# Two transformer layers with mixtures of experts on eight cores: another order of refills, splits and constants in the first experts, and maxima by half a batch entry in both attentions

## The chip, the cores and the metric

The program runs on the 8 cores of one Trainium2 chip. Each core has two of the 16 batch entries (256 tokens of width 256) and reads all of the weights; the cores exchange nothing. The metric is the time of the slowest core in device microseconds, as the median of several runs. Engines are named as in the profile: PE (matmul), PEld (weight load), DVE (VectorE), ACT (ScalarE), POOL (GpSimd), SP (SyncE, which issues the loads).

## The reference

`x` has shape (16, 128, 256). Four sublayers follow each other, each on a layer-normalised `x`, scaled by the tanh of a gate and added to `x`:

```
x = x + tanh(g_xattn[0]) * depool(layernorm(x), ctx)        # 256x256 projection, decay scan over the context
x = x + tanh(g_ffn[0])   * experts0(layernorm(x))           # 8 experts, top 2, hidden 1024, silu-gated
x = x + tanh(g_xattn[1]) * cross_attention(layernorm(x))    # 16 heads of 64, 128 keys and one null key, output norm
x = x + tanh(g_ffn[1])   * latent_layer(layernorm(x))       # 16 heads of 8, then 8 experts, top 2, hidden 512, gelu
# experts0: h = xf W0[e] + b0[e];  g = silu(xf W1[e] + b1[e]);  y = (h*g) W2[e] + b2[e];  out = sum_e combine[e] * y
```

All experts are computed for all tokens and weighted with `combine`.

## The kernel before

**Precision.** Every float32 weight is split into two bfloat16 parts, a high one (`Stream.high`, on ACT, two instructions of 128x1024) and a low one (`Stream.low`, the difference to the float32 source: four instructions of 128x512 on POOL, or one of 128x2048 on DVE where `on_vector` says so). A product takes three matmul passes: high by high, high by low, low by high.

**The stream.** The large weights come as 38 chunks of 1 MB in fixed order: chunk 0 holds half of the cross attention's key weights, 1 to 3 expert 0 (W1, W0, W2), 4 the other half of the keys (`KEYS[1]`), then three chunks for each of experts 1 to 7 (5 to 25), 26 and 27 values, 28 Q, 29 OUT, and 30 to 37 the eight experts of the last sublayer. The float32 data land in four raw places; chunks 4 and 5 land in two lent places, which are the split slots 6 and 7, so chunk 6 can't be split until chunk 4's low part is made. Chunk i (from 6 on) goes to place (i-6) mod 4, and `Stream.load` on SP waits until the chunk that was there is split. SP works in order, so a wait there holds all later loads, small ones too.

**The first experts.** The work of 8 experts is 32 pairs n of 128-row blocks (four pairs for an expert). On PE, `up(n)` has 12 matmuls for the gate (into bank GB) and 12 for the up product (bank UB), and `down(n-2)` 12 more, all of 128x256: 3.93 us for a pair at the full clock. The up product of pair n needs the low part of the hidden values of pair n-2 (`s_lo`, L1004 on DVE, tile g_e_hg). The other engines follow in a loop over n written out by hand: ACT does `high(n-1)` (L988), `activate(n)` (L982) and then splits one chunk (L205); DVE does `low(n-1)` (L1004), `multiply(n)` (L998, two instructions), then pieces of the gate, low parts of chunks (L210) and `collect` (L1017); POOL makes low parts (L210), with constants between them. In round 7 DVE makes the gate's weights (`two_weights`, L826 to L832), which PE turns behind `down(6)` (`gate0.turn_weights`, L852). In round 12 DVE makes the constants of the cross attention, the latent attention and the second gate in one go (L1272 to L1280, L1484 to L1486, L742 and L744).

**The attentions.** Banks 0 to 3 hold the scores of batch entry 0, banks 4 to 7 those of entry 1; a half is two of these banks. PE computes scores; DVE takes maxima over keys (`largest`, L1300; in the latent attention L1642) and makes the negated maxima; PE turns them (L1180, L1551), ACT copies them to nmxT (L1248, L1610), and PE computes the scores again in turned form with the maxima added by a further matmul (`turned_scores`: L1193 and L1196; L1561 and L1563). ACT takes exponentials, two instructions for a bank (L1259, L1260; L1616, L1617), one for bank 3 of the cross attention, whose copy DVE makes. DVE makes the low part (L1325, L1654), PE multiplies with the values. In the cross attention POOL, in order, multiplies the null key's share with its value (`null_values`, L1123, once ACT has made `null_share`, L1252) for entry 0 and 1, makes the low part of chunk 33 (L210) and then divides the outputs of entry 0 (L1129), which PE turns next (L1226). `keep_clock` (L128) is filler: matmuls of 128x512 on ones whose result nobody reads.

## Time and profile before

| | |
|---|---|
| time, median of 3 runs | 293.77 us (293.23 to 296.44) |
| profiled execution | 292.48 us; span of its slowest core (core 3) 290.8 us |
| spans of the 8 cores | 286.5 to 290.8 us |
| PE busy on core 3 | 269.4 us (93%) |
| DVE, ACT, POOL busy | 186.8, 187.8, 169.0 us (64%, 65%, 58%) |
| DMA | 42.66 MB, mean 147 GB/s |

The span runs from the first to the last instruction on a core; the execution's time is 1.7 us more than the longest span. A timeline row gives start, duration, engine and line, operation, tiles out<-in, count of instructions, and in brackets the idle time before it with what ended it. First experts: about 25 to 167 us of core 3's span; cross attention: 181 to 219; latent attention: 216 to 239; last experts: 242 to the end.

### The profile page before, as it was taken

Reading aid. Unit: us, or ns where it says so; the run is one execution under the profiler, and the core shown is the slowest. Engines: PE = TensorE matmul, PEld = TensorE weight load, DVE = VectorE, ACT = ScalarE, POOL = GpSimd, SP = SyncE. Lnnn points to the kernel's source line nnn. Section 1 sums busy time; section 2 is a strip of 40 time slices with the busy share of each in tenths; the row PEclk is TensorE's granted clock in tenths of the full one; section 3 lists DMA queues with packets and bytes.
Section 4 is the critical chain, followed back from the end, with each engine's and each line's share of the span. In section 5 each row is a group of like instructions: output and inputs, shape, how many; then the busy total and the mean of one; then the engine's idle time right before and its main releaser. Section 6 shows DMA issues by size and latency. Waiting matters only on the chain. (4 is left out here: it accounts for less than half of the span.)

```text
span 290.8 us, 6687 instructions; the slowest of 8 cores (286.5 to 290.8 us)
## 1 busy us (share of the span) xinstructions
PE 269.4 (93%) x2723; PEld 221.7 (76%) x2723; DVE 186.8 (64%) x363; ACT 187.8 (65%) x326; POOL 169.0 (58%) x177
## 2 busy tenths in 40 slices
PE   5897999998898799999999999999999789999993
PEld 1675888886687688888888865867777567888882
DVE  3767635999569947465663736688788843764343
ACT  2579767981877568585868567778516846973550
POOL 3009797699789997969599534839445000560000
PEclk9999999999999799999999999999999957999999
DMA  6899597669996486748767570440300000000001
GB/s 163 216 334 210 185 281 231 202 117 281 288 296 241 149 291 169 265 148 219 219 189 246 158 276 2 147 147 22 127 2 0 6 0 0 2 3 0 2 0 37
DMA packets 24971, 42.66 MB, mean 147 GB/s; under 512 B 1842, under 2 KB 17260, under 8 KB 24940
## 3 DMA queue, kind: packets, MB, share of 16 engines
q1 hardware_dynamic: 24784, 42.10, 48.5%
q8 instruction: 21, 0.34, 0.5%
q10 hardware_dynamic: 156, 0.13, 0.1%
q14 instruction: 10, 0.08, 0.1%
HBM read 41.97 MB, written 0.26 MB: 145 GB/s over the span
## 5 line engine op out<-in xcount | busy, mean ns | idle before, releaser
L210 POOL TENSOR_TENSOR g_ws_split<-g_ws_raw,g_ws_split 128x512 bf16<-128x512 f32 x104 | 131.4, 1298 | 77.9 <-ACT g_ws_split L205 62.0
L945 PE MATMUL banks<-g_sh_zt,g_ws_split 128*128 128x256 bf16 x960 | 114.5, 275 | 7.3 <-DVE g_e_hg L1004 5.2
L945 PEld LDWEIGHTS banks<-g_sh_zt,g_ws_split 128*128 128x128 bf16 x960 | 93.8, 99 | 21.0 <-DVE g_e_hg L1004 5.9
L205 ACT ACTIVATE g_ws_split<-g_ws_raw 128x1024 bf16<-128x1024 f32 x72 | 71.9, 1053 | 13.7 <-DMA g_ws_raw<-in_L_ffn_W 11.0
L962 PE MATMUL banks<-g_ws_split,g_e_hg 128*128 128x256 bf16 x576 | 71.0, 275 | 0.1
L962 PEld LDWEIGHTS banks<-g_ws_split,g_e_hg 128*128 128x128 bf16 x576 | 56.8, 99 | 7.7 <-DVE g_kv_kt L587 0.4
L1004 DVE TENSOR_TENSOR g_e_hg<-banks,g_e_hg 128x512 bf16<-128x512 f32 x48 | 33.0, 688 | 41.6 <-ACT g_e_hg L988 41.5
L998 DVE SCALAR_TENSOR_TENSOR banks<-banks,g_eb_col,g_e_acted 128x256 f32<-128x256 f32 x64 | 28.1, 485 | 23.9 <-PE banks L945 23.9
L982 ACT ACTIVATE g_e_acted<-banks,g_eb_col 128x256 f32<-128x256 f32 x64 | 26.8, 472 | 15.9 <-PE banks L945 15.9
L988 ACT ACTIVATE g_e_hg<-banks 128x512 bf16<-128x512 f32 x48 | 28.5, 595 | 12.8 <-DVE banks L998 12.3
L210 DVE TENSOR_TENSOR g_ws_split<-g_ws_raw,g_ws_split 128x2048 bf16<-128x2048 f32 (+1 forms) x11 | 25.4, 2306 | 0.5 <-ACT g_ws_split L205 0.5
L984 ACT ACTIVATE banks<-banks,g_eb_col 128x256 f32<-128x256 f32 x32 | 13.0, 444 | 13.1 <-PE banks L945 13.1
L128 PE MATMUL banks<-g_sh_ones 128*128 128x512 bf16 x45 | 14.7, 444 | 3.8 <-POOL dp_tri L322 2.9
L1017 DVE SCALAR_TENSOR_TENSOR g_sh_x<-banks,g_g_cw,g_sh_x 128x256 f32<-128x256 f32 x32 | 14.0, 475 | 4.4 <-PE banks L962 4.4
L122 ACT ACT_TABLE_LOAD x9 | 11.5, 1283 | 2.6 <-issue 2.4
L558 PE MATMUL banks<-kx_ctxT,g_ws_split 128*128 128x256 bf16 x96 | 11.2, 273 | 0.0
L210 POOL TENSOR_TENSOR g_ws_split<-g_ws_split 128x512 bf16<-128x512 f32 x8 | 10.1, 1307 | 1.6 <-ACT g_ws_split L205 1.6
L575 PE MATMUL banks<-g_ws_split,kx_ctxT 128*128 128x512 bf16 x48 | 10.9, 379 | 0.0
L558 PEld LDWEIGHTS banks<-kx_ctxT,g_ws_split 128*128 128x128 bf16 x96 | 9.3, 98 | 1.4 <-DVE kx_ctxT L539 0.2
L128 PEld LDWEIGHTS banks<-g_sh_ones 128*128 128x128 bf16 x45 | 4.6, 113 | 6.9 <-POOL dp_tri L322 2.9
L575 PEld LDWEIGHTS banks<-g_ws_split,kx_ctxT 128*128 128x128 bf16 x48 | 4.7, 98 | 5.0
L1123 POOL TENSOR_TENSOR g_xa_o<-g_xa_pn,g_xa_nv 128x1024 f32<-128x1024 f32 x2 | 3.9, 1934 | 5.7 <-ACT g_xa_pn L1252 5.7
(264 smaller groups left out, 301.0 us busy)
## 6 DMA issues: line engine op xcount, KB each, us to landing
g_ws_raw<-in_L_ffn_W SPq DMA_DIRECT2D x23, 1024.0 KB, 9.3
g_ws_raw<-in_L_ffn_w SPq DMA_DIRECT2D x16, 512.0 KB, 4.5
g_ws_raw<-in_L_xattn_Wkv SPq DMA_DIRECT2D x3, 1024.0 KB, 8.2
g_ws_split<-in_L_xattn_Wkv SPq DMA_DIRECT2D x1, 1024.0 KB, 20.3
g_ws_split<-in_L_ffn_W SPq DMA_DIRECT2D x1, 1024.0 KB, 17.9
g_ws_raw<-in_L_xattn_Wq SPq DMA_DIRECT2D x1, 1024.0 KB, 6.2
g_ws_raw<-in_L_xattn_Wout SPq DMA_DIRECT2D x1, 1024.0 KB, 5.3
dp_ctx<-in_ctx SPq DMA_DIRECT2D x1, 512.0 KB, 4.8
```

The lines of the kernel that those rows point to most:

```text
L128: pe.matmul(self.ps[:, bank, :], self.ones[:, 0:P], self.ones[:, :], start=True, stop=True)
L205: act.activation(self.split[:, i % self.SPLIT, 0, cols], self.source(i)[:, cols], ACT.Copy).then_inc(self.s_high, 1)
L210: low = eng.tensor_tensor(self.split[:, i % self.SPLIT, 1, cols], self.source(i)[:, cols], self.split[:, i % self.SPLIT, 0, cols], ALU.sub ...
L558: mm = pe.matmul(self.S.ps[:, bank, (m % 2) * T:(m % 2 + 1) * T], self.stream.part(Stream.KEYS[i], wp, 2)[:, j, m * P:m * P + P], self.ctx ...
L575: mm = pe.matmul(self.S.ps[:, self.VBANKS[q], :], self.ctxT[:, ap, k, b * P:b * P + P], self.stream.part(Stream.VALUES + k // 2, wp, 2)[:, ...
L945: mm = pe.matmul(self.S.ps[:, bank, i * T:(i + 1) * T], self.in_weights(which, wp)[:, k, m * P:m * P + P], self.S.zt[:, ap, k, :], start=( ...
L962: mm = pe.matmul(self.out(e, b), self.hg[:, n % self.SLOTS, ap, i * T + b * P:i * T + (b + 1) * P], self.down_weights(weights, wp)[:, m, : ...
L982: act.activation(dst, src, ACT.Silu, bias=self.bcol[:, 0, col:col + 1]).then_inc(self.s_act, 1)
L988: act.activation(self.hg[:, n % self.SLOTS, 0, :], self.product_bank(n), ACT.Copy).then_inc(self.s_hi, 1)
L998: dve.scalar_tensor_tensor(out=self.product_bank(n)[:, cols], in0=self.product_bank(n)[:, cols], scalar=self.bcol[:, 1, col:col + 1], in1= ...
L1004: dve.tensor_tensor(self.hg[:, n % self.SLOTS, 1, :], self.product_bank(n), self.hg[:, n % self.SLOTS, 0, :], ALU.subtract).then_inc(self. ...
L1017: dve.scalar_tensor_tensor(out=S.x[:, b, :], in0=self.out(e, b), scalar=self.gate.cw[:, b, e:e + 1], in1=S.x[:, b, :], op0=ALU.mult, op1=A ...
```

## The change

In the stream and the first experts:

- Chunks 6, 7, 8, 9 go to places 1, 2, 0, 3 instead of 0, 1, 2, 3, and repeat so.
- Chunk 4's low part is made on DVE (one instruction) instead of POOL (four).
- ACT splits chunks 11 to 24 one or two rounds later than before (table TURN, which has the round for each of chunks 3 to 30); the rest stay. On DVE the low part of a chunk comes one round behind its split, and stands ahead of the gate's pieces of that round instead of behind them.
- The latent attention's weights are loaded in three portions behind chunks 14, 15 and 16 (before: all behind chunk 13); the cross attention's small rows behind 18 and the second gate's behind 19 (before: both behind 11).
- POOL makes the latent attention's constants one batch of chunks earlier, ahead of chunk 11; DVE makes the latent constants in round 19, the cross ones in 21, the second gate's in 23.
- Chunk 1's two high instructions on ACT stand before and behind the second root, both ahead of the normalised tokens' high part.

In both attentions negated maxima, turning, copy and turned scores go by halves (two banks) instead of by batch entries; `nmx` and `nmxT` have a part for each half and are shared by both attentions; exponentials are ordered by single banks; eleven filler matmuls are taken out of the cross and latent stretches (7 fillers in four calls become 2 in one, and 10 in four become 4 in two). POOL makes chunk 35's low part behind the last latent maxima instead of behind the second norm.

```diff
@@ Stream
+    REFILL = (1, 2, 0, 3)
     def on_vector(self, i):
-        return i == self.OUT or any(i == self.expert(e)[2] for e in range(E))
+        return i in (self.KEYS[1], self.OUT) or any(i == self.expert(e)[2] for e in range(E))
     def place(self, i):
-        return i if i < len(self.places) else (i - len(self.places)) % self.RAW
+        return i if i < len(self.places) else self.REFILL[(i - len(self.places)) % self.RAW]
@@ load
-            before = i - (len(self.places) if i < len(self.places) + self.RAW else self.RAW)
+            before = self.place(i) if i < len(self.places) + self.RAW else i - self.RAW
@@ Cross (Latent alike)
-    def turn_maxima(self, pe, b):
-        pe.wait_ge(self.s_nmx, b + 1)
-        pe.transpose(self.S.ps[:, 4 * b + 3, 0:P], self.nmx[:, b, :], self.S.ident[:, :]).then_inc(self.s_nmxt, 1)
+    def turn_maxima(self, pe, b, half):
+        pe.wait_ge(self.s_nmx, 2 * b + half + 1)
+        pe.transpose(self.S.ps[:, 4 * b + 2 * half + 1, 0:P], self.nmx[:, b, half, :], self.S.ident[:, :]).then_inc(self.s_nmxt, 1)
@@ sync
-                if i == AHEAD + 4:
+                if i in range(AHEAD + 7, AHEAD + 10):
+                    la.load(sp, i - AHEAD - 7)
+                if i == AHEAD + 11:
                     cross.load(sp)
+                if i == AHEAD + 12:
                     gate1.load(sp)
-                if i == AHEAD + 6:
-                    la.load(sp)
@@ scalar
+        TURN = (0, 1, 2, 2, 3, 4, 5, 6, 8, 9, 10, 12, 13, 14, 15, 16, 17, 18, 20, 21, 22, 23, 24, 25, 26, 28, 29, 30)
+        split_at = lambda i: TURN[i - Stream.FFN0 - 2]
-                if n < 3:
-                    split(Stream.FFN0 + 2 + n)
-                if 2 <= n < 4 * PER - 1:
-                    split(Stream.KEYS[1] + n)
-                elif n >= 4 * PER and n < N0 and mp < 3:
-                    split(batch(e)[mp])
+                for i in range(Stream.FFN0 + 2, REST):
+                    if split_at(i) == n:
+                        split(i)
@@ tensor, cross attention
             cross.null_scores(pe, 0)
-            for half in range(2):
-                cross.scores(pe, 0, half)
+            cross.scores(pe, 0, 0)
             cross.null_scores(pe, 1)
-            for half in range(2):
-                cross.scores(pe, 1, half)
-            cross.turn_maxima(pe, 0)
-            S.keep_clock(pe, 0, 2)
-            for half in range(2):
-                cross.turned_scores(pe, 0, half)
-            pe.wait_ge(cross.s_mx, 3)
-            S.keep_clock(pe, 4, 3)
-            cross.turn_maxima(pe, 1)
-            S.keep_clock(pe, 4, 2)
+            cross.scores(pe, 0, 1)
+            cross.turn_maxima(pe, 0, 0)
+            cross.scores(pe, 1, 0)
+            cross.turned_scores(pe, 0, 0)
+            cross.turn_maxima(pe, 0, 1)
+            cross.scores(pe, 1, 1)
+            cross.turn_maxima(pe, 1, 0)
+            cross.turned_scores(pe, 0, 1)
             cross.turned_scores(pe, 1, 0)
+            cross.turn_maxima(pe, 1, 1)
+            S.keep_clock(pe, 6, 2)
             cross.values(pe, 0, 0)
@@ tensor, latent attention
             S.keep_clock(pe, 3, 2)
             la.scores(pe, 0)
-            la.project(pe, 1)
+            la.project(pe, 1, 0)
+            la.turn_maxima(pe, 0, 0)
+            la.project(pe, 1, 1)
+            la.project_values(pe, 1)
+            la.turned_scores(pe, 0, 0)
+            la.turn_maxima(pe, 0, 1)
+            la.turned_scores(pe, 0, 1)
+            la.scores(pe, 1)
+            la.turn_maxima(pe, 1, 0)
             S.keep_clock(pe, 4, 2)
-            la.turn_maxima(pe, 0)
-            S.keep_clock(pe, 4, 2)
-            la.turned_scores(pe, 0, 0)
-            la.scores(pe, 1)
-            la.turned_scores(pe, 0, 1)
-            pe.wait_ge(la.s_mx, 1)
-            S.keep_clock(pe, 4, 4)
-            la.turn_maxima(pe, 1)
-            S.keep_clock(pe, 4, 2)
-            for half in range(2):
-                la.turned_scores(pe, 1, half)
+            la.turned_scores(pe, 1, 0)
+            la.turn_maxima(pe, 1, 1)
+            S.keep_clock(pe, 6, 2)
+            la.turned_scores(pe, 1, 1)
@@ gpsimd
-            pool.wait_ge(n2.s_lo, NT)
+            pool.wait_ge(la.s_nmx, 2 * NT)
```

How the order moves, at three places. DVE in round 7 of the first experts, before (L998: multiply(7); L826 to L832: the gate's weights; L210: low part of chunk 10; L1004: low(7)):

```order
L998 SCALAR_TENSOR_TENSOR banks<-banks,g_eb_col,g_e_acted 128x256 x2
L826 TENSOR_SCALAR g_g_scale<-g_sh_gates 128x1
L828 TENSOR_SCALAR g_g_val<-g_g_top,g_g_scale 128x2
L829 TENSOR_SCALAR g_g_val<-g_g_top,g_g_scale 128x2
L830 TENSOR_TENSOR g_g_pr<-g_g_best,g_g_val 128x16
L831 TENSOR_TENSOR g_g_rest<-g_g_second,g_g_val 128x16
L832 TENSOR_TENSOR g_g_cw<-g_g_rest,g_g_pr 128x16
L210 TENSOR_TENSOR g_ws_split<-g_ws_raw,g_ws_split 128x2048
L1004 TENSOR_TENSOR g_e_hg<-banks,g_e_hg 128x512
```

The same place on DVE in the changed kernel (line numbers are one higher):

```order
L999 SCALAR_TENSOR_TENSOR banks<-banks,g_eb_col,g_e_acted 128x256 x2
L211 TENSOR_TENSOR g_ws_split<-g_ws_raw,g_ws_split 128x2048
L827 TENSOR_SCALAR g_g_scale<-g_sh_gates 128x1
L829 TENSOR_SCALAR g_g_val<-g_g_top,g_g_scale 128x2
L830 TENSOR_SCALAR g_g_val<-g_g_top,g_g_scale 128x2
L831 TENSOR_TENSOR g_g_pr<-g_g_best,g_g_val 128x16
L832 TENSOR_TENSOR g_g_rest<-g_g_second,g_g_val 128x16
L833 TENSOR_TENSOR g_g_cw<-g_g_rest,g_g_pr 128x16
L1005 TENSOR_TENSOR g_e_hg<-banks,g_e_hg 128x512
```

The low part of chunk 10 has moved ahead of the six small instructions that make g_g_cw.

DVE in round 12, before (the end of the constants: cross attention, latent attention, second gate, then low(12)):

```order
L1279 TENSOR_SCALAR g_xa_lns<-g_xa_lns,g_sh_gates 128x256
L1280 TENSOR_SCALAR g_xa_lnb<-g_xa_lnb,g_sh_gates 128x256
L1484 TENSOR_SCALAR g_la_low_i<-g_la_low_i 128x1 x2
L1485 CAST g_la_low_rows<-g_la_low_i 128x2
L1486 TENSOR_SCALAR g_la_low_rows<-g_la_low_rows 128x2
L742 CAST g_g_w<-g_g_wraw 128x16
L744 TENSOR_TENSOR g_g_w<-g_g_wraw,g_g_w 128x16
L1004 TENSOR_TENSOR g_e_hg<-banks,g_e_hg 128x512
```

DVE in rounds 19 to 21 of the changed kernel:

```order
L999 SCALAR_TENSOR_TENSOR banks<-banks,g_eb_col,g_e_acted 128x256 x2
L1483 TENSOR_SCALAR g_la_low_i<-g_la_low_i 128x1 x2
L1484 CAST g_la_low_rows<-g_la_low_i 128x2
L1485 TENSOR_SCALAR g_la_low_rows<-g_la_low_rows 128x2
L1005 TENSOR_TENSOR g_e_hg<-banks,g_e_hg 128x512
L999 SCALAR_TENSOR_TENSOR banks<-banks,g_eb_col,g_e_acted 128x256 x2
L1005 TENSOR_TENSOR g_e_hg<-banks,g_e_hg 128x512
L999 SCALAR_TENSOR_TENSOR banks<-banks,g_eb_col,g_e_acted 128x256 x2
L1272 MEMSET g_xa_nkb 128x2
L1275 CAST g_xa_nkb<-g_xa_nk 64x1
L1276 TENSOR_TENSOR g_xa_nkb<-g_xa_nk,g_xa_nkb 64x1
```

The latent constants and the cross constants now have two rounds between them, and the second gate's (L743, L745) follow two rounds later.

ACT in the cross attention, before (L1248: copy of turned maxima; L1252: null share; L1259 and L1260: exponentials of a bank):

```order
L1248 ACTIVATE g_xa_nmxT<-banks 128x128
L1252 ACTIVATE g_xa_pn<-g_xa_dn 128x16
L1259 ACTIVATE g_xa_pt<-banks 128x512
L1260 ACTIVATE banks<-banks 128x512
L1259 ACTIVATE g_xa_pt<-banks 128x512
L1260 ACTIVATE banks<-banks 128x512
L1248 ACTIVATE g_xa_nmxT<-banks 128x128
L1252 ACTIVATE g_xa_pn<-g_xa_dn 128x16
L1259 ACTIVATE g_xa_pt<-banks 128x512
L1260 ACTIVATE banks<-banks 128x512 x2
```

The same place on ACT in the changed kernel:

```order
L1249 ACTIVATE g_xa_nmxT<-banks 128x128
L1259 ACTIVATE g_xa_pt<-banks 128x512
L1260 ACTIVATE banks<-banks 128x512
L1249 ACTIVATE g_xa_nmxT<-banks 128x128
L1259 ACTIVATE g_xa_pt<-banks 128x512
L1260 ACTIVATE banks<-banks 128x512
L1253 ACTIVATE g_xa_pn<-g_xa_dn 128x16
L1259 ACTIVATE g_xa_pt<-banks 128x512
L1260 ACTIVATE banks<-banks 128x512
L1249 ACTIVATE g_xa_nmxT<-banks 128x128
L1260 ACTIVATE banks<-banks 128x512
L1249 ACTIVATE g_xa_nmxT<-banks 128x128
```

There are four copies for two; the third null-share row (L1253 of entry 1) follows the fourth copy, behind the exponentials of all of entry 0, where it stood behind its first half.

## Rows read from the trace of the kernel before

**Rows 1.** Span and mean granted TensorE clock of the slowest core

```profile
core 3: 290.8 us, clock 0.977
```

**Rows 2.** Waits of PE, core 3: us in total, times, longest us

```profile
PE banks L945 <- DVE g_e_hg L1004: 5.2, 4, 2.8
```

**Rows 3.** Timeline of PE, core 3, first experts: start, us, engine, line, operation, [idle<-releaser]

```profile
28.84 6.71 PE L945 MATMUL banks<-g_sh_zt,g_ws_split 128*128 128x256 bf16 x60 [1.71 <-POOL g_ws_split L210]
...
67.86 0.38 PE L852 MATMUL banks<-g_sh_ident,g_g_cw 128*8 128x128 f32 x2
...
70.66 1.49 PE L945 MATMUL banks<-g_sh_zt,g_ws_split 128*128 128x256 bf16 x12 [1.11 <-DVE g_e_hg L1004]
...
96.12 2.26 PE L945 MATMUL banks<-g_sh_zt,g_ws_split 128*128 128x256 bf16 x12 [2.81 <-DVE g_e_hg L1004]
98.17 2.41 PE L962 MATMUL banks<-g_ws_split,g_e_hg 128*128 128x256 bf16 x12
...
167.22 2.75 PE L575 MATMUL banks<-g_ws_split,kx_ctxT 128*128 128x512 bf16 x12
```

**Rows 4.** Two stretches of core 3: PE, PEld, DVE, ACT, POOL busy, PEclk, DMA, GB/s

```profile
96.66:100.07 3.41, 3.41 (x18) 2.44 (x17) 3.41 (x3) 3.19 (x5) 3.41 (x3) 0.50 0.58 201
...
233.19:243.43 10.24, 8.86 (x77) 6.15 (x74) 4.47 (x11) 3.65 (x9) 0.00 (x0) 0.50 0.00 0
```

**Rows 5.** Timeline of ACT, core 3, first experts

```profile
72.33 2.00 ACT L205 ACTIVATE g_ws_split<-g_ws_raw 128x1024 bf16<-128x1024 f32 x2 [6.08 <-DMA g_ws_raw<-in_L_ffn_W]
```

**Rows 6.** Landing times of stream loads issued in 60 to 68, then 112 to 130

```profile
DMA to landing us min/median/max: 11.0/11.8/12.6
...
DMA to landing us min/median/max: 5.3/5.3/5.7
```

**Rows 7.** Timeline of DVE, core 3, first experts

```profile
63.43 0.87 DVE L998 SCALAR_TENSOR_TENSOR banks<-banks,g_eb_col,g_e_acted 128x256 f32<-128x256 f32 x2
...
66.78 1.02 DVE L832 TENSOR_TENSOR g_g_cw<-g_g_rest,g_g_pr 128x16 f32<-128x16 f32 x1
67.72 2.28 DVE L210 TENSOR_TENSOR g_ws_split<-g_ws_raw,g_ws_split 128x2048 bf16<-128x2048 f32 x1
69.93 0.68 DVE L1004 TENSOR_TENSOR g_e_hg<-banks,g_e_hg 128x512 bf16<-128x512 f32 x1
...
89.11 0.06 DVE L1272 MEMSET g_xa_nkb<- 128x2 uint32 x1
...
93.10 0.33 DVE L1484 TENSOR_SCALAR g_la_low_i<-g_la_low_i 128x1 int32<-128x1 int32 x2
...
94.94 0.52 DVE L744 TENSOR_TENSOR g_g_w<-g_g_wraw,g_g_w 128x16 bf16<-128x16 f32 x1
```

**Rows 8.** Timeline of PE, core 1, first experts

```profile
94.04 2.54 PE L945 MATMUL banks<-g_sh_zt,g_ws_split 128*128 128x256 bf16 x12 [2.08 <-DVE g_e_hg L1004]
...
165.15 1.03 PE L575 MATMUL banks<-g_ws_split,kx_ctxT 128*128 128x512 bf16 x4
```

**Rows 9.** Timeline of ACT, core 3, cross attention

```profile
191.18 0.28 ACT L1248 ACTIVATE g_xa_nmxT<-banks 128x128 bf16<-128x128 f32 x1 [0.72 <-PE banks L1180]
...
192.62 0.60 ACT L1259 ACTIVATE g_xa_pt<-banks 128x512 bf16<-128x512 f32 x1 [1.06 <-PE banks L1196]
```

**Rows 10.** Timeline of POOL, core 3, cross attention

```profile
195.35 1.94 POOL L1123 TENSOR_TENSOR g_xa_o<-g_xa_pn,g_xa_nv 128x1024 f32<-128x1024 f32 x1 [1.78 <-ACT g_xa_pn L1252]
197.24 4.51 POOL L210 TENSOR_TENSOR g_ws_split<-g_ws_raw,g_ws_split 128x512 bf16<-128x512 f32 x4
201.71 2.08 POOL L1129 TENSOR_TENSOR g_xa_o<-g_xa_o,g_xa_rsum 128x512 f32<-128x512 f32 x2
```

**Rows 11.** Timeline of PE, core 3, cross attention

```profile
203.94 1.07 PE L1226 MATMUL banks<-g_sh_ident,g_xa_o 128*128 128x128 f32 x8
```

**Rows 12.** Timeline of ACT, core 3, latent attention

```profile
225.86 0.60 ACT L1616 ACTIVATE g_xa_pt<-banks 128x512 bf16<-128x512 f32 x1 [0.44 <-PE banks L1561]
...
230.86 0.60 ACT L1616 ACTIVATE g_xa_pt<-banks 128x512 bf16<-128x512 f32 x1 [0.71 <-PE banks L1561]
```

210 lines of the change are left out of this document (111 added, 99 removed).

## The prediction

> **What bounds the kernel now.** I read the views in this order. The list of cores comes first: core 3 sets the time with 290.8 us [rows 1]. Then PE's waits and timeline: in the first experts PE runs 12-matmul blocks back to back, so what it does not do there is lost for good. On core 3, up to the values (first row of L575, 167.22), it waits 1.71 us for POOL and four times for DVE's low part, 5.2 in all: 1.11, 2.81, and 1.3 for the other two, near 75 and 85 us. Behind the 2.81 the blocks take 2.26 and 2.41 us where 1.49 is usual [rows 2, 3]. The stretch view says why: PE's granted clock is 0.50 (1.2 instead of 2.4 GHz) from 96.66 to 100.07, right behind that idle time [rows 4].
>
> Next, what made them. ACT and DVE show two causes. First, ACT works in order and stood 6.08 us at a split whose chunk had not landed [rows 5]; the stream loads issued at 60 to 68 us, among the small loads of the cross attention, second gate and latent attention, took 11.0 to 12.6 us to land, those at 112 to 130 took 5.3 [rows 6]. Behind the blocked split stand `high` of the hidden values, then DVE's low part, then PE's up product: the 1.3. Second, lumps on DVE between `multiply(n)` and `low(n)`: 89.11 to 95.46 in round 12, the constants, for the 2.81; and the gate's weights plus chunk 10's low part, until 70.61, in round 7, for the 1.11 [rows 7, 3].
>
> In the attentions PE waits for short round trips PE, DVE, PE, ACT, PE, and at the end ACT's exponentials are the chain. PE runs at half clock from 233.19 to 243.43 [rows 4].
>
> **The change part by part.**
>
> *First experts, waits removed.* Chunks 11, 12, ... have no small loads ahead of them until chunk 14, are wanted a round later, and chunk 12's load is issued when SP would otherwise issue the cross attention's rows. At 5.3 us for a load, chunk 12, issued near 59, is there at 64 and is split near 70: no wait. The later splits leave POOL little: chunk 12's low part is wanted about 12 us after its split starts, and POOL has 3.8 us of constants and two low parts of 4.5 us [rows 10] in that time; I see 1.5 to 2 us to spare. So the 1.3 goes. The constants' lump of 6.35 us becomes about 0.8, 4.0 (89.11 to 93.10) and 1.5 in three rounds [rows 7]. How much lump is free? In round 7 `multiply` ended at 64.3, `low(7)` at 70.61, and PE had needed it at 70.66 - 1.11 = 69.55, so some 5.3 us from multiply to the end of low, less 0.7 for low itself, gives 4.6. The 4.0 fits, but pushes the next round, which has a low part of 2.28 and a `collect`: 0.2 us lost at most. So 2.81 goes, and with it the half clock: (2.26 - 1.49) + (2.41 - 1.49) = 1.7 us [rows 3]. Sum on core 3: 1.3 + 2.81 + 1.7 = 5.8; its values would start at 161.4. Core 1 had 2.08 idle and a slow block behind it too (2.54), so about the same 1.7 [rows 8]: 165.15 - 3.8 = 161.4. So both gain to the same place, and core 1 does not hold the time back. I take 5.6, with 0.2 for the new lump.
>
> *The 1.71* ends with POOL's first half of chunk 2's low part [rows 3]. ACT delivers that chunk some 1 us earlier, but POOL has chunk 1's half ahead of it, which starts when the tokens are normalised as before: a gain of 0 to 0.3, taken as 0.
>
> *Round 7.* The order rows show chunk 10's low part (2.28) moving ahead of the instructions that make g_g_cw. PE turns g_g_cw behind down(6), and before it did so at 67.86, just as the last of them ended at 67.80 [rows 3, 7]. With unchanged durations g_g_cw comes at 70.1: PE stands 2.2 us there instead of 1.11 later, since low(7) is then hidden: a loss of 1.1. From the other side: these instructions are 128x2 and 128x16; L832 took 1.02 us beside POOL's low part, and small ones like the latent constants take 0.33 for two [rows 7]. POOL has constants there now, so all six may end at 68.4: PE stands 0.6, a gain of 0.6. I take 0, ends -0.6 and +1.1.
>
> The row shows 1.02 us for 128x16 elements [rows 7]. By the Trainium skill (SBUF — State Buffer, "SBUF: two separate sides") a DVE instruction with two SBUF inputs and a GpSimd one that reads SBUF exclude each other, and the loser waits the whole instruction. Memsets do not read, so by that rule most of POOL's constants would let DVE pass, and the forecast would be 288.6 instead of 289.1.
>
> *Chunk 4 on DVE* costs DVE 2.28 in round 1, where DVE stands idle soon after, and ends ACT's wait for it; PE's row in that time is dense but for the waits named, so it is worth nothing to PE [rows 2]. The refill order starts two loads earlier, while the lent chunks are still landing: nothing for PE either.
>
> *Cross attention.* One half's turned scores take PE 1.06 us, a copy 0.28 [rows 9]. The first turned half can start when its own maxima are there, so the first exponential starts about 0.8 earlier than 192.62. But the copies hang in ACT's row: the maxima of (1,0) are copied behind the exponentials of bank 2, PE then needs 1.06 for turned (1,0) and 0.2 to turn (1,1), and ACT, with only half an exponential pair (0.5) between, stands about 0.8 before it can copy (1,1). Two more copies cost 0.35. So the last exponential is 0.3 to 0.6 later than before, and DVE's low parts behind it too. The null share of entry 1 has moved behind that fourth copy, from 195.3 to about 197.2. On POOL it is the start of `null_values(1)` (1.94), low part (4.51), division (2.08), in order [rows 10]; before, these ended at 203.79, and PE's turning, which needs the first, started at 203.94 [rows 11]. Now the first division ends at 197.3 + 1.94 + 4.51 + 1.05 = 204.8: about 0.9 late. I take +0.9; ends -0.8 (the early start carried through) and +1.6 (both divisions late).
>
> *Latent attention.* The maxima's first half lets ACT start at about 225.1 instead of 225.86. The second entry's start was 230.86 [rows 12]; its first half now needs maxima of half the size but stands behind eight exponentials and two copies from 225.1 on, so 229.5 + 0.3 (copy) + 0.65 (turned half) = 230.4. One more copy: the last exponential is 0.3 earlier. Ends -0.9 and +0.3. Moving POOL's chunk 35 away is included; its user is expert 5, 30 us later.
>
> *Half clock.* PE has eleven fillers fewer, and new gaps of 1 to 1.4 us while ACT works. The stretch at 0.50 is there anyway; it may begin earlier on a core, by as much as the first one lasted (3.41) [rows 4], where a turned half then takes 0.65 more. I add 0.3; ends 0 and 1.7, what such a stretch cost at 96.66.
>
> **Sum.** -5.6 + 0 + 0.9 - 0.3 + 0.3 = -4.7. Against the profiled execution: 292.48 - 4.7 = 287.8. The median of the runs is 293.77, 1.3 above that execution; from there it is 289.1, which I forecast.
>
> **The rivals.**
>
> - *A, the halves pay too.* For it: both first exponentials start earlier. Against: ACT's order and POOL's queue. Both at their good ends: -5.6 - 0.6 - 0.8 - 0.9 = -7.9, so 285.9.
> - *B, given back.* Round 7 at +1.1, POOL's divisions at +1.6, half clock at +1.7: -5.6 + 1.1 + 1.6 - 0.3 + 1.7 = -1.5, so 292.3. For it: each is an in-order queue or an idle time that the order rows show.
> - *C, the wait moves with the small loads.* The cross attention's rows now stand between chunks 18 and 19. If 19, issued when POOL frees its place (near 96), lands after 12.6 us as its like did [rows 6], ACT stands until 108.4 where some 106.3 would do: 2.1 idle and 1.7 for the clock give back 3.8: -0.9, so 292.9. Against it: then only 0.4 MB of small loads surround it, not 1 MB.
> - *D, slower.* PE loses its clock in the cross attention. Idle time of 2.08 and 2.81 was followed by slow blocks on both cores shown [rows 3, 8]. The new gap is 1.4. If it sufficed and the level stayed until PE is dense again, work from 194 to 228, at 2.41 for 1.49 us, would add up to 10: with the gains some 298. It turns the sign once the low level covers more than about 12 us of such work, at (2.41 - 1.49) / 2.41 lost in each.
>
> By the Trainium skill (TensorE: Matmul & The Clock Gate, "What's actually happening") the slow level is the default and activity releases it. That speaks against taking fillers out, and is the ground of D; the drop behind the 2.81 us agrees.
>
> **How the numbers follow.** Chances: forecast 0.55, A 0.20, B 0.11, C 0.09, D 0.05. A measurement of this kernel tells about 1% from no change: 290.8 and 296.7. Forecast and A are below 290.8 but for the forecast's upper tail (0.05) and B's lower one (0.02): faster 0.72. B, C and that tail: same 0.23. Slower 0.05. The range 285.5 to 292.5 leaves out D, C's upper part and A's lower part. The forecast's own range is 287.5 to 291.
>
> **What the profile would show.** Right: no PE idle time above 0.5 us between 72 and 160 and no 0.50 there; values near 161.4 on all cores; PE waiting for g_g_cw instead of g_e_hg near 68; ACT idle 0.8 before the fourth copy; PE's turning of outputs released by POOL's division, some 37.5 + 0.9 us behind the values' start. Wrong: ACT waiting for a DMA near 103, PE waiting for POOL's low parts near 81, or a granted clock of 0.50 between 100 and 225.

## The result, and the profile after

The changed kernel is slower: the four runs of it are 300.04, 300.64, 311.96 and 312.5 us (median 306.3), against 294.01 for the kernel before. The two longer ones are left out of the comparison, since a pair of cores had a granted clock near 0.87 in them. The ratio of the others is 1.018, with a 95% interval of 1.011 to 1.025; whether the loss is over 2% stays open. Forecast were 289.1 us, and 285.5 to 292.5 as the range.

The profiled execution took 300.64 us, 8.2 more than the one before. The list of cores, which answers to [rows 1]:

```profile
core 1: 285.9 us, clock 0.976
core 2: 290.3 us, clock 0.971
core 3: 286.3 us, clock 0.970
core 4: 298.5 us, clock 0.954
```

The other four end at 286.4 to 288.0. So six cores stand at 285.9 to 288.0 (before, all eight: 286.5 to 290.8), one at 290.3, and one, core 4, sets the time.

**Core 4.** What its PE waited for (us in total, times, longest), beside [rows 2]:

```profile
PE banks L946 <- DVE g_e_hg L1005: 8.8, 3, 8.1
...
PE banks L946 <- POOL g_ws_split L211: 1.7, 1, 1.7
...
PE banks L853 <- DVE g_g_cw L833: 1.2, 1, 1.2
```

The kind of wait that the change was to remove has one case of 8.1 us. Its place on PE's timeline, core 4:

```profile
139.87 2.72 PE L946 MATMUL banks<-g_sh_zt,g_ws_split 128*128 128x256 bf16 x12 [8.12 <-DVE g_e_hg L1005]
142.38 2.77 PE L963 MATMUL banks<-g_ws_split,g_e_hg 128*128 128x256 bf16 x12
```

Behind the idle time the 12-matmul blocks take 2.72 and 2.77 us where 1.49 is usual. DVE's timeline there, core 4, says what made `g_e_hg` late:

```profile
124.77 0.83 DVE L1280 TENSOR_SCALAR g_xa_lnb<-g_xa_lnb,g_sh_gates 128x256 f32<-128x256 f32 x1
...
126.13 0.87 DVE L999 SCALAR_TENSOR_TENSOR banks<-banks,g_eb_col,g_e_acted 128x256 f32<-128x256 f32 x2
126.91 11.43 DVE L211 TENSOR_TENSOR g_ws_split<-g_ws_raw,g_ws_split 128x2048 bf16<-128x2048 f32 x1
138.26 0.86 DVE L1018 SCALAR_TENSOR_TENSOR g_sh_x<-banks,g_g_cw,g_sh_x 128x256 f32<-128x256 f32 x2
```

The low part of chunk 22, an instruction that takes 2.28 us in [rows 7], took 11.43. POOL in the same time, core 4:

```profile
126.15 1.14 POOL L1475 TENSOR_TENSOR g_la_brow<-lw_braw,g_la_brow 1x512 bf16<-1x512 f32 x1
127.25 8.93 POOL L211 TENSOR_TENSOR g_ws_split<-g_ws_raw,g_ws_split 128x512 bf16<-128x512 f32 x8
136.14 2.66 POOL L1473 CAST g_la_brow<-lw_braw 1x512 bf16<-1x512 f32 x1
```

POOL ran eight subtractions of 1.12 us each without a pause, and DVE's one came through only behind the eighth: 136.14 + 2.2 is its end, 138.34. The cast that POOL had next took 2.66 us where it takes 0.60 elsewhere, so it stood while DVE worked. I call this the lockout, and a core that has it a hit core. The constants of the cross attention (L1280 is their last row) stand right ahead on DVE. On core 1, the same instructions in the same order, first DVE, then POOL:

```profile
125.80 3.28 DVE L211 TENSOR_TENSOR g_ws_split<-g_ws_raw,g_ws_split 128x2048 bf16<-128x2048 f32 x1
```

```profile
125.72 1.14 POOL L1475 TENSOR_TENSOR g_la_brow<-lw_braw,g_la_brow 1x512 bf16<-1x512 f32 x1
126.83 11.08 POOL L211 TENSOR_TENSOR g_ws_split<-g_ws_raw,g_ws_split 128x512 bf16<-128x512 f32 x8
```

Here DVE got in at the first change of instruction on POOL and was done in 3.28; POOL's eight took 11.08, 2.2 more, which nobody waits for. So one order of instructions has two outcomes, and they differ by 8 us on DVE. What differs ahead of it is the moment. DVE's instruction on core 4 starts 0.76 us behind the start of POOL's small subtraction (126.91 for 126.15), on core 1 0.08 us (125.80 for 125.72), and 0.08 on five more cores, which all took 3.28. Core 2, the eighth, took 2.28: its POOL stood for ACT ahead of the run.

```profile
130.27 10.94 POOL L211 TENSOR_TENSOR g_ws_split<-g_ws_raw,g_ws_split 128x512 bf16<-128x512 f32 x8 [0.42 <-ACT g_ws_split L206]
```

Of the 28 core spans in its four runs that are not of a pair at 0.87, 10 are 295.5 or more, and 18 lie between 285.4 and 290.3. Only one of the ten has a trace; I read the others as the same event by their spans, which stand apart by almost 6 us. With eight cores and the slowest counting, nearly every run has one.

In the kernel before, core 1's POOL stood for ACT ahead of its three runs of eight behind 105 us; the middle one:

```profile
126.24 10.40 POOL L210 TENSOR_TENSOR g_ws_split<-g_ws_raw,g_ws_split 128x512 bf16<-128x512 f32 x8 [2.45 <-ACT g_ws_split L205]
```

All eight cores of the kernel before stood 2.12 to 2.47 us there; in the changed kernel only core 2 did. A pause is not the only way in, though: in the kernel before, DVE's low parts near 67 and near 94 to 97 us met POOL's subtractions without one, and took 2.28 and 3.03 to 3.17 us on all eight cores.

The price of it, in the stretch view (columns as in [rows 4]), core 4 and then two stretches of core 3, which was not hit:

```profile
135.34:145.58 10.24, 5.71 (x28) 3.96 (x28) 7.89 (x12) 3.70 (x6) 5.26 (x5) 0.50 0.43 87
```

```profile
96.66:100.07 3.41, 3.41 (x34) 3.06 (x32) 3.24 (x4) 2.70 (x5) 3.33 (x2) 1.00 0.99 124
...
222.02:239.09 17.07, 15.19 (x176) 10.22 (x175) 10.23 (x20) 8.33 (x20) 4.50 (x4) 0.50 0.01 1
```

8.12 idle, and 5.71 of work at half clock, of which half (2.9) is lost: 11.0 us. Core 4's values start at 172.77; on six others at 160.5 to 161.7. On core 3 the stretch that had 0.50 in [rows 4] has 1.00 now: that part of the forecast came.

**Core 3, first experts.** PE's timeline, against [rows 3]:

```profile
28.21 1.03 PE L946 MATMUL banks<-g_sh_zt,g_ws_split 128*128 128x256 bf16 x8 [1.72 <-POOL g_ws_split L211]
...
68.28 0.38 PE L853 MATMUL banks<-g_sh_ident,g_g_cw 128*8 128x128 f32 x2 [1.21 <-DVE g_g_cw L833]
...
160.52 1.67 PE L576 MATMUL banks<-g_ws_split,kx_ctxT 128*128 128x512 bf16 x7
```

Values start at 160.52, forecast 161.4, before 167.22. The 1.7 for POOL is as it was; round 7 has 1.21 for `g_g_cw` in place of 1.11 for `g_e_hg`. DVE there, against [rows 7]: two of the six small instructions take about 1 us beside POOL, as one did before. The row of POOL is the second of three memsets, which it ran from 66.77 to 67.65, just while L830 stood.

```profile
63.39 2.28 DVE L211 TENSOR_TENSOR g_ws_split<-g_ws_raw,g_ws_split 128x2048 bf16<-128x2048 f32 x1
...
65.77 1.08 DVE L829 TENSOR_SCALAR g_g_val<-g_g_top,g_g_scale 128x2 f32<-128x2 f32 x1
66.76 0.94 DVE L830 TENSOR_SCALAR g_g_val<-g_g_top,g_g_scale 128x2 f32<-128x2 f32 x1
```

```profile
67.04 0.33 POOL L1438 MEMSET g_la_v<- 128x288 bf16 x1
```

**Core 2** shows the late chunk of rival C. Chunk 19's load was issued at 94.96, behind the cross attention's rows, and landed 15.6 us later. ACT's timeline, against [rows 5], and PE's:

```profile
110.60 2.00 ACT L206 ACTIVATE g_ws_split<-g_ws_raw 128x1024 bf16<-128x1024 f32 x2 [7.01 <-DMA g_ws_raw<-in_L_ffn_W]
```

```profile
113.87 2.74 PE L946 MATMUL banks<-g_sh_zt,g_ws_split 128*128 128x256 bf16 x12 [3.29 <-DVE g_e_hg L1005]
116.40 1.86 PE L963 MATMUL banks<-g_ws_split,g_e_hg 128*128 128x256 bf16 x12
```

Its values start at 165.26 and it ends at 290.3. On core 3 the same load landed by 106.05.

**Attentions, core 3.** From the start of the values to the end it took 125.8 us; before, 123.6. ACT, against [rows 9, 12]:

```profile
185.09 0.60 ACT L1259 ACTIVATE g_xa_pt<-banks 128x512 bf16<-128x512 f32 x1 [1.16 <-PE banks L1197]
...
190.23 0.28 ACT L1249 ACTIVATE g_xa_nmxT<-banks 128x128 bf16<-128x128 f32 x1 [0.93 <-PE banks L1181]
...
219.87 0.60 ACT L1615 ACTIVATE g_xa_pt<-banks 128x512 bf16<-128x512 f32 x1
...
225.77 0.60 ACT L1615 ACTIVATE g_xa_pt<-banks 128x512 bf16<-128x512 f32 x1 [1.46 <-PE banks L1561]
```

POOL, against [rows 10], and PE, against [rows 11]:

```profile
190.69 1.94 POOL L1124 TENSOR_TENSOR g_xa_o<-g_xa_pn,g_xa_nv 128x1024 f32<-128x1024 f32 x1 [1.22 <-ACT g_xa_pn L1253]
...
197.04 2.08 POOL L1130 TENSOR_TENSOR g_xa_o<-g_xa_o,g_xa_rsum 128x512 f32<-128x512 f32 x2
```

```profile
198.40 1.43 PE L1227 MATMUL banks<-g_sh_ident,g_xa_o 128*128 128x128 f32 x8
...
203.47 1.21 PE L1227 MATMUL banks<-g_sh_ident,g_xa_o 128*128 128x128 f32 x8 [0.15 <-POOL g_xa_o L1130]
```

Reckoned from the start of the values, the first exponential is 0.83 earlier (24.57 for 25.40), the fourth copy waits 0.93, and the turning of outputs begins at 37.88 (before 36.72). In the latent attention the two entries' exponentials start at 59.35 and 65.25 (before 58.64 and 63.64).

### The profile page after: what moved, and what is told of

It is laid out like the page before. It is cut to its first block, busy times and chain, and to the rows that moved or that the text cites. A ratio compares the mean times of both kernels' runs of the same rounds, so it can differ in the third digit from the quotient of the medians.

```text
span 298.5 us, 6679 instructions; the slowest of 8 cores (285.9 to 298.5 us)
## 1 busy us (share of the span) xinstructions
PE 271.9 (91%) x2716; PEld 223.4 (75%) x2716; DVE 198.2 (66%) x368; ACT 188.6 (63%) x330; POOL 162.9 (55%) x172
## 4 chain that ended last, share of the span: by engine, by line
PE 58%; DVE 13%; POOL 9%; issue 7%; ACT 7%; DMA 4%; DVEq 0%; POOLq 0%; SPq 0%
PE banks L946 22%; PE banks L963 14%; POOL g_ws_split L211 6%; DMA g_ws_raw<-in_L_ffn_W 4%; PE banks L576 3%; ACT g_ws_split L206 3%; DVE g_ws_split L211 2%; DVE banks L999 2%; PE banks L559 2%; PE banks L1145 2%; PE banks L1522 1%; PE banks L128 1%; DVE g_e_hg L1005 1%; POOL g_xa_o L1130 1%; PE banks L412 1%
## 5 line engine op out<-in xcount | busy, mean ns | idle before, releaser
L211 POOL TENSOR_TENSOR g_ws_split<-g_ws_raw,g_ws_split 128x512 bf16<-128x512 f32 x104 | 124.2, 1230 | 87.8 <-ACT g_ws_split L206 43.9
L211 DVE TENSOR_TENSOR g_ws_split<-g_ws_raw,g_ws_split 128x2048 bf16<-128x2048 f32 (+1 forms) x11 | 33.6, 3058 | 0.0
L128 PE MATMUL banks<-g_sh_ones 128*128 128x512 bf16 x34 | 12.6, 494 | 2.9 <-POOL dp_tri L323 2.9
L1475 POOL TENSOR_TENSOR g_la_wqk<-lw_wraw,g_la_wqk 128x512 bf16<-128x512 f32 x4 | 8.5, 2120 | 0.3
L128 PEld LDWEIGHTS banks<-g_sh_ones 128*128 128x128 bf16 x34 | 3.9, 124 | 5.4 <-POOL dp_tri L323 2.9
```

The lines of the kernel that those rows point to most:

```text
L128: pe.matmul(self.ps[:, bank, :], self.ones[:, 0:P], self.ones[:, :], start=True, stop=True)
L211: low = eng.tensor_tensor(self.split[:, i % self.SPLIT, 1, cols], self.source(i)[:, cols], self.split[:, i % self.SPLIT, 0, cols], ALU.sub ...
```

## The experiments

**Which half of the change is it?** One kernel has the new first experts and the old attentions, the other the reverse.

*stream_only*: the hunks of the stream, loads, splits and constants; both attentions, and POOL's place for chunk 35, as before.

> The changed stream and first experts, with both attentions as before. Theory 1 (the loss comes from DVE's low part of chunk 22 waiting for a run of POOL's): cores that are not hit end some 2.6 us earlier than in the changed kernel, with spans of 283 to 285 us; hit cores end 11 us later, at 295; one to five of the eight are hit in a run, so the time is about 297 us, 1.01 of before. Theory 2 (the attentions' new order makes the loss): no core is hit, and the time is 287 to 289 us, 0.98 of before.

*attn_only*: the rest of the change on the old first experts.

> The kernel before with the changed attentions alone. Theory 1: no core shows a DVE low part over 4 us in the first experts; from the values to the last matmul it takes 2.6 us more, so 296.5 us, 1.009 of before. Theory 2 (the attentions' order makes the loss of 6 us or more): 300 us, 1.02 of before. My prediction's terms for the attentions say +0.9: 294.7 us, 1.003.

Measured: stream_only 310.77 us, ratio 1.056 (1.049 to 1.064); attn_only 299.79, ratio 1.015 (1.008 to 1.022). Both halves cost, in different ways.

stream_only shows something that neither the kernel before nor the changed one had shown much. The cores of its profile:

```profile
core 0: 308.1 us, clock 0.882
core 1: 308.3 us, clock 0.878
core 2: 285.2 us, clock 0.982
```

Core 0 in the stretch view:

```profile
73.47:233.33 159.86, 158.79 (x1468) 125.25 (x1473) 93.69 (x167) 94.92 (x156) 106.56 (x92) 0.81 0.52 158
```

For 160 us a pair of cores (0 and 1, and 4 and 5) has a granted clock of 0.81, and PE has no idle time in which to make good. By their mean clock (under 0.9) this happened to 17 of 24 pairs in its runs, to none of 44 in the kernel before timed beside it, and, in later timings, to 1 of 52 and 3 of 56 pairs of the kernel before; the changed kernel has it on 2 of 16 pairs. Of the 14 cores not touched by it two are at 297.3 and 297.7, so the lockout occurs with the old attentions too. The other twelve have a median span of 285.2; the old kernel's cores have 288.3: the new first experts are worth about 3 us to a core that nothing disturbs.

attn_only has no 0.81 and no lockout. Its core median is 291.3, 3.0 above before. What lies above that in 299.79 I put down to the old first experts: in its profile core 0, the slowest, has PE waiting 6.40 us at 81.07, behind an ACT that stood 11.65 for a chunk, the like of [rows 5]. No other run of it has a trace, so that the same made the longest cores there (up to 298.3) is not shown.

**What decides the lockout?** First, the changed kernel again beside the variants.

*after_again*: no edit.

> The changed kernel unchanged, beside the three others, for the spans of its cores on this chip. In the measured runs of the change 10 of 28 cores with an undisturbed clock took 296 to 298.6 us, the others 285.4 to 290.3. If the lockout of DVE by POOL in round 22 makes the difference, hit cores show the low part of chunk 22 at 11.4 us with DVE's request 0.76 us behind the start of POOL's piece, the others 3.28 us with 0.08 us.

Measured: 9 of 34 cores with an undisturbed clock are at 295.5 or above (10 of 28 before); its five times are 292.14 to 313.39, three of them over 312 with a pair at a mean clock near 0.87. The lockout belongs to the kernel, not to a chip. In its trace two cores are hit, with 11.41 and 11.43 us, and DVE's instruction starts 0.77 and 0.76 us into POOL's small subtraction; on the other six it starts 0.07 to 0.08 us into it and takes 3.27 to 3.28, as was expected. The traces of stream_only (above) and fillers (below) fit: two at 0.76 and 0.77 hit, six at 0.07 to 0.08 not.

*late_request*: DVE asks later for chunk 22's low part.

```diff
+                if n == 22:
+                    for i, w in enumerate((HALF, 32)):
+                        dve.tensor_reduce(late[:, i:i + 1], S.ones[:, 0:w], AX.X, ALU.max)
                 while mine and n >= low_at(mine[0]):
                     W.low(dve, mine.pop(0))
```

> The changed kernel with two short reductions on DVE (some 0.69 us together, bf16 ones from SBUF, result unused) ahead of chunk 22's low part in round 22. Theory 1 (what decides is when DVE asks within POOL's piece: 0.08 us behind its start gets the next boundary, 0.76 us behind it is locked out until POOL's run of eight pieces is over): nearly all cores with an undisturbed clock ask at 0.7 to 0.8 us and show 11.4 us; spans of 296 to 299 us on six or more of eight. Theory 2 (the moment within the piece is not what decides): no more hit cores than in the changed kernel, one to five of eight, and a request at 0.76 us that gets in at the next boundary.

Measured: 301.44 us, ratio 1.025 (1.018 to 1.033), 10 of 30 cores hit. DVE and POOL on core 0 (hit) and core 1 (not hit):

```profile
128.44 10.75 DVE L211 TENSOR_TENSOR g_ws_split<-g_ws_raw,g_ws_split 128x2048 bf16<-128x2048 f32 x1
```

```profile
128.10 3.38 POOL L211 TENSOR_TENSOR g_ws_split<-g_ws_raw,g_ws_split 128x512 bf16<-128x512 f32 x3
```

```profile
126.79 2.59 DVE L211 TENSOR_TENSOR g_ws_split<-g_ws_raw,g_ws_split 128x2048 bf16<-128x2048 f32 x1
```

```profile
126.02 1.14 POOL L1475 TENSOR_TENSOR g_la_brow<-lw_braw,g_la_brow 1x512 bf16<-1x512 f32 x1
127.13 3.26 POOL L211 TENSOR_TENSOR g_ws_split<-g_ws_raw,g_ws_split 128x512 bf16<-128x512 f32 x1
```

Core 0 asked 0.34 us into POOL's first subtraction and was locked out; core 1 asked 0.34 ahead of the run, 0.77 into the small subtraction, and got in. But core 4 of the changed kernel had asked at just that point (126.91, for 126.15 and 127.25 on POOL) and was locked out. So the moment of the request alone doesn't decide it; something else must count too. All five traced cores of late_request that asked 0.76 or 0.77 us into the small subtraction got in, and all five of the changed kernel and fillers that asked there were locked out.

What sets the moment can be followed one step back in the traces. Over after, after_again, fillers, late_request and stream_only, on cores with an undisturbed clock, the seven locked out had ACT standing 3.69 to 5.40 us for chunk 19; the ones that got in without a pause of POOL's had stood 3.42 or less. Two stood longer, 7.01 and 8.37; there POOL paused ahead of its run, and DVE got in. This is a reading of the traces; no run changed the landing of chunk 19 alone.

*pause*: the pieces of each of POOL's low parts have a one-element memset between them, at the places where DVE was expected to get in.

```diff
@@ low_part
+            if at > first:
+                eng.memset(self.pause[:, 4 * i + at // width:4 * i + at // width + 1], 0.0)
```

> The changed kernel with a memset of one element a partition on POOL between the pieces of each low part (three for a chunk, some 0.1 us each). Theory 1 (DVE is locked out by a run of POOL's subtractions and gets in where another kind of instruction stands): no DVE low part over 3.5 us; POOL is 0.3 us later for each chunk, which its waits hide; no core at 297 to 298.5 us, the slowest at 287 to 290 us. Theory 2 (POOL's run doesn't matter): one to five cores of each run at 297 to 298.5 us, as in the changed kernel.

Measured beside the kernel before, at a time when one die (cores 4 to 7) had a lower clock in all runs of both: 305.82 us beside 304.6. These times are set by that die, so the cores of die 0 are what can be compared: their median span is 293.9 for 292.4 before, and 13 of 44 are at 297.0 or above (one before). So it is no gain. DVE and POOL on core 0:

```profile
157.63 8.82 DVE L214 TENSOR_TENSOR g_ws_split<-g_ws_raw,g_ws_split 128x2048 bf16<-128x2048 f32 x1
```

```profile
158.53 0.09 POOL L213 MEMSET g_ws_pause<- 128x1 bf16 x1
158.58 2.26 POOL L214 TENSOR_TENSOR g_ws_split<-g_ws_raw,g_ws_split 128x512 bf16<-128x512 f32 x2
```

DVE stood through the memsets as well, and other cores and chunks show 7.68, 7.10 and 4.24; the 4.24 ended when POOL stood for ACT. An instruction on POOL that writes one element is no opening. This one failed as a remedy; I had thought that it would be one. It shows one thing more. The 8.82 (also on core 3) and the 7.68 stand at 158 to 160 us, at the low part of another chunk, with no constants on DVE in the three rounds ahead; at that place the changed kernel's POOL stood for ACT (0.25 to 1.58 us on seven cores). So a lockout needs no constants ahead of it.

*cross_consts_20* and, the same kernel again on another chip, *cross_consts_20b*: DVE makes the cross attention's constants in round 20, so that they don't stand in the round ahead of chunk 22's low part.

```diff
-                if n == 5 * PER + 1:
+                if n == 5 * PER:
                     cross.consts_dve(dve)
```

> The changed kernel with DVE's constants of the cross attention in round 20 instead of 21, so that chunk 22's low part in round 22 comes at the time that PE's and ACT's work sets, and no longer behind a late low part of the hidden values. Theory 1 (the phase between DVE's request and POOL's pieces decides): the meeting of round 22 moves by some tenths of a microsecond against POOL's pieces; either no core is hit there and the slowest core is at 287 to 290 us, 290 us in all, or the hits turn up in other cores, but not with the same frequency (10 of 28 undisturbed cores before). Theory 2 (the hit has nothing to do with the lump in round 21): one to five cores in each run at 297 to 298.5 us, time 300 us.

> The kernel of cross_consts_20 again, on another chip. Theory 1 (the loss is the lockout that the constants of round 21 bring about): on cores with an undisturbed clock spans of 285 to 291 us, none at 296 to 299, no low part of DVE's over 4 us; the time is 290 to 291 us, 0.985 to 0.99 of before. Theory 2 (a chance of that chip): one to five hit cores in each run.

Measured: no core locked out. In the first, timed together with pause, 0 of 32 cores of die 0 are at 295.5 or above (spans 286.6 to 293.2, median 289.65, the kernel before 292.4 there); in the second 0 of 70, and 292.53 us for 295.9 before, ratio 0.990 (0.987 to 0.994), with one of 36 pairs at 0.81. DVE and POOL of cross_consts_20b, core 1:

```profile
126.45 2.57 DVE L211 TENSOR_TENSOR g_ws_split<-g_ws_raw,g_ws_split 128x2048 bf16<-128x2048 f32 x1
```

```profile
125.73 1.14 POOL L1475 TENSOR_TENSOR g_la_brow<-lw_braw,g_la_brow 1x512 bf16<-1x512 f32 x1
127.73 2.32 POOL L211 TENSOR_TENSOR g_ws_split<-g_ws_raw,g_ws_split 128x512 bf16<-128x512 f32 x1 [0.86 <-ACT g_ws_split L206]
```

With one number changed the whole change is faster than the kernel before. POOL now stands 0.86 for ACT ahead of its run, as it did before the change. This shows that the constants in round 21 are a condition of the lockout in round 22. The traces show how the meeting moved: on all 40 cores of the five traces with the constants in round 20, either POOL stood for ACT ahead of its run (0.84 us or more, 28 cores), or DVE asked some 0.28 us into POOL's one-row cast, ahead of the small subtraction, and got in at the cast's end (12 cores).

**Does the lockout occur by itself?** Four kernels with nothing but the two (their output is zeros, none of the layers is computed): DVE makes 128x2048 subtractions of two SBUF tiles at many moments of a run of POOL's 128x512 subtractions.

*meeting*: the plain meeting. *meeting2*: DVE's delay made in PSUM instead of by a memset to SBUF. *meeting3*: with ACT's copies, one-row pieces and semaphores between. *meeting4*: with the cross constants ahead of it in the kernel's order.

> This kernel computes nothing of the reference: its output is zeros. It measures one thing by itself on each core, 48 delays for each of three forms. GpSimd (POOL) runs eight subtractions of 128x512 back to back (bf16 <- f32, bf16, as a low part), and DVE starts one subtraction of 128x2048 (a chunk's low part) after a delay of about 0.1 to 2.5 us. Form 1: as it is. Form 2: POOL has a one-element memset between its pieces. Form 3: DVE's subtraction is cut into four of 128x512. Theory 1 (the phase decides): on core 4 of the changed kernel DVE asked 0.37 us before POOL's piece ended and got in only when the run was over (11.43 us); on core 1 it asked 1.06 us before the end and got in at the next boundary (3.28 us). So in form 1 some delays give 2.3 to 3.4 us, and those in the last part of a piece give the rest of the run plus 2.3 us, up to about 11 us; in form 2 none is over 3.5 us. Theory 2 (something else in the full kernel held DVE, such as transfers or ACT): all of form 1 are 2.3 to 3.4 us.

> As in meeting (output zeros, nothing of the reference computed), but the delay ahead of DVE's subtraction is a copy from PSUM to PSUM, which reads and writes no SBUF, and the form with cut pieces is left out. In meeting the delay was itself a DVE write to SBUF, and POOL's first piece stood until DVE's subtraction was over (3.23 us left each time), so that no phase was tested. Theory 1 (the phase decides): without pauses, delays that end in the last 0.4 us or so of a piece of POOL's give DVE's subtraction up to 11 us, others 2.3 to 3.4; with a one-element memset between POOL's pieces none is over 3.5 us. Theory 2 (something else in the full kernel): all are 2.3 to 3.4 us.

> As in meeting2 (output zeros, nothing of the reference computed), nearer to the kernel: DVE's subtraction of 128x2048 follows an operation on PSUM of 128x256, and both it and the first and fifth of POOL's eight pieces wait for the same semaphore, which is long there. Three forms of 96 delays, 12.5 ns apart: as said; with ACT copying 128x1024 from float32 to bfloat16 at the same time; and with a copy and a subtraction of one row (1x512) on POOL ahead of its run. Theory 1 (a lockout by phase that one of these three makes possible): in one of the forms a stretch of delays gives 7 to 11 us. Theory 2 (it takes something that is not here, such as PE's or the transfers' accesses, or the order of the two engines' earlier requests): all are 2.3 to 3.4 us, as in meeting2, where every request got in 0.13 us ahead of the recorded end of the piece.

> Output zeros, nothing of the reference computed. DVE and POOL alone, in the order of rounds 21 and 22 of the changed kernel. POOL: three subtractions of 128x512, a copy and a subtraction of 128x256, a copy and a subtraction of one row, eight of 128x512, again a row. DVE, after a delay on PSUM that grows by 12.5 ns in 96 steps: the cross attention's constants (memset, copies and subtractions of 64x1, two multiplications of 128x256 in SBUF), a subtraction and two products on PSUM, then the subtraction of 128x2048. The second form has an operation on PSUM in place of the constants. Theory 1 (the order of the earlier requests decides): in the first form some offsets give 7 to 11 us for the subtraction of 128x2048, and in the second form none does. Theory 2 (it takes PE, ACT or transfers as well): all are 2.3 to 3.4 us in both.

Measured: never more than 3.34 us. meeting itself tested nothing: DVE's memset held POOL off, DVE came first and took 2.23 each time. In the other three DVE got in at the next change of instruction on POOL, at all moments tried. POOL and DVE of meeting2, core 0:

```profile
31.17 9.86 POOL L140 TENSOR_TENSOR m_plo<-m_praw,m_phi 128x512 bf16<-128x512 f32 x7 [0.20 <-DVE m_tick L118]
```

```profile
31.23 3.24 DVE L122 TENSOR_TENSOR m_lo<-m_raw,m_hi 128x2048 bf16<-128x2048 f32 x1
```

meeting4 shows what the constants do. With them ahead, over 96 delays 12.5 ns apart and on all eight cores, DVE's instruction started 0.07 to 0.09 or 0.76 to 0.77 us into POOL's small subtraction and nowhere between; with a PSUM operation in their place it started anywhere in it. These are the two moments of the changed kernel (0.08 and 0.76). But at 0.76 DVE got in here, after 2.59 us. So two such streams and the constants ahead of them are not enough. What else it takes (PE at work, the transfers, ACT's writes) stays open; I did not try it.

**Is it the fillers that the attentions lack?**

*fillers*: the changed kernel with nine filler matmuls back.

```diff
@@ cross attention, between turned_scores(pe, 0, 1) and (pe, 1, 0)
+            S.keep_clock(pe, 4, 5)
@@ latent attention, between turn_maxima(pe, 0, 1) and turned_scores(pe, 0, 1)
+            S.keep_clock(pe, 4, 4)
```

> The changed kernel with nine filler matmuls in the two new idle times: five ahead of the turned scores of the cross attention's half (1,0), four ahead of the latent attention's half (0,1). Theory 1 (of the 2.6 us that the attentions lose on core 3, about 1 is the half clock that begins a stretch earlier): the stretch at 0.50 begins 3.4 us or more later on the cores where it is 13.7 or 17.1 us long, and cores end 0.7 to 1.3 us earlier: those not hit at 285 to 286 us where they were at 286 to 288. Theory 2 (the loss is in ACT's order and the maxima alone): no difference over 0.3 us.

*fillers_20*: the same, with the constants in round 20.

> cross_consts_20 with the nine fillers of the kernel fillers. Theory 1 (each stretch of 3.4 us by which the half clock begins earlier costs the latent attention 0.6 to 0.75 us): cores whose stretch at 0.50 is 10.2 us long go from the latent scores to the last experts in 21.1 us, those with 13.7 in 21.9, those with 17.1 in 22.5; the fillers make the short one more frequent, and the time is 0.3 to 1 us below cross_consts_20b. Theory 2 (fillers raise how often a pair of cores gets the level 0.81): that level on more than 4 of 24 pairs, against 0 to 3 in cross_consts_20b.

Measured: fillers, timed together with pause, has 7 of 24 cores hit on die 0 and the others at 287.4 to 291.0: fillers do nothing against the lockout. fillers_20: 292.79 us, ratio 0.990 (0.984 to 0.996), none of 44 hit; 2 of 24 pairs at 0.81. One core's stretch at 0.50, core 0 of fillers_20:

```profile
229.30:239.50 10.20, 9.47 (x74) 6.94 (x72) 2.95 (x8) 3.27 (x8) 0.00 (x0) 0.50 0.01 2
```

It is some 10.2 long, as in [rows 4], for 17.07 without the fillers on core 3; three of the eight cores have it so. From the latent scores to the last layer's first experts such cores take 21.08 us, those with 13.7 at 0.50 take 21.84, those with 17.1 take 22.3 to 22.6: each 3.4 us more at 0.50 costs some 0.7. The kernel before took 21.32 with its 10.24. But the times are those of cross_consts_20b, so nothing is left of that saving in them.

**Which version is best?** *stream_20*: the new first experts with constants in round 20, the old attentions. *stream_20_bare*: the same without the eleven fillers (and the two waits that stand with them).

```diff
@@ cross attention
-            pe.wait_ge(cross.s_mx, 3)
-            S.keep_clock(pe, 4, 3)
             cross.turn_maxima(pe, 1)
-            S.keep_clock(pe, 4, 2)
@@ latent attention
             la.turn_maxima(pe, 0)
-            S.keep_clock(pe, 4, 2)
...
-            pe.wait_ge(la.s_mx, 1)
-            S.keep_clock(pe, 4, 4)
```

> Stream and first experts of the changed kernel, the cross attention's constants in round 20 instead of 21, and both attentions of the kernel before. Theory 1 (the loss is the lockout of round 22, and the attentions' new order costs 2.6 us): on cores with an undisturbed clock spans of 283.5 to 287 us, none at 295 to 298; the time is 288 us, 0.98 of before. Theory 2 (PE without its idle times draws more and the chip grants a lower clock, as in stream_only, where 17 of 24 pairs of cores had 0.81 from 73 to 233 us): 305 us or more, with that level on at least one pair in each run.

> stream_20 (changed stream and first experts, constants in round 20, attentions of the kernel before) without eleven of the attentions' filler matmuls (five in the cross, six in the latent attention). Theory 1 (the fillers decide on the level 0.81): at most 3 of 24 pairs of cores have it, and the slowest core is at 287 to 289 us in most runs, 290 us in all. Theory 2 (they don't): as in stream_20, 8 or more of 24 pairs, and 309 to 312 us in nearly every run.

Measured: stream_20 311.0 us, ratio 1.061 (1.053 to 1.069), with 11 of 32 pairs at 0.81, at least one in each of its eight executions, and none of the 42 other cores locked out. stream_20_bare 290.73 (289.18 to 292.56), ratio 0.986 (0.981 to 0.991), with no pair of 24 at 0.81 in six executions, and no core of 48 locked out. It is faster than the kernel before, and its 290.73 stands beside 292.53 for cross_consts_20b on the same chip. The 0.81, which begins at 73 us, was not seen once eleven fillers and two waits behind 180 us were taken out. But the two kernels ran on different chips: stream_only and stream_20 each on one, stream_20_bare on a third, where cross_consts_20b and fillers_20 had the level on 1 of 36 and 2 of 24 pairs only. stream_20 was not run there. So that the fillers decide on it is not shown, and how something later could act on something earlier stays open.

## Why the prediction was wrong, point by point

**The step that failed** is this one: "The 4.0 fits, but pushes the next round, which has a low part of 2.28 and a `collect`: 0.2 us lost at most." The lump of cross constants moved to round 21 and the low part of chunk 22 in round 22 cost 11.0 us on the core that set the time (8.12 idle, 2.9 at half clock), not 0.2. The prediction had given 2.28 us to that low part from [rows 7], where DVE had got in just between two subtractions of POOL's. Against a run on POOL the instruction takes 2.3 to 3.3, or what is left of the run and 2.3 more, about 11 for eight pieces. The trace of before showed POOL's pause at this meeting (2.45 for ACT on core 1); the prediction counted what work POOL had, "1.5 to 2 us to spare", and not that the change would end this pause. That the constants in round 21 are needed for the lockout in round 22 is shown by cross_consts_20 and 20b; meeting4 shows that they bring DVE's request to one of two moments. Why the later moment is locked out in this kernel, and not in meeting4 or late_request, is open.

The Trainium skill (SBUF — State Buffer, "SBUF: two separate sides") says of the two engines' shared port that "whichever [...] starts first gets the pair for the whole instruction; the other fully blocks". By that rule DVE would wait for one POOL instruction, 1.12 us at most, and meeting2 to meeting4 agree with it (about 1.0 above 2.28 in the longest, 3.34). The 11.43, across eight instructions of POOL, and the 8.82 across subtractions and memsets, do not. I had used this rule for the small instructions only, and there my reading of it, that memsets would let DVE pass, did not come out either: L830 took 0.94 us beside three memsets.

**First experts, -5.6.** Right on core 3: 160.52 for a forecast 161.4, a gain of 6.7, with the 2.81 and the 1.3 gone; clock 1.00 from 96.66 on, nothing for POOL near 81. The 1.71 stayed, as forecast. Six cores have their values at 160.5 to 161.7 where the old kernel's were at 163.2 to 167.2, so the gain of a typical core is smaller than that of the slowest, some 3 us by stream_only.

**Round 7, 0.** The sum is right, and by the named change of waits: 1.21 for `g_g_cw` in place of 1.11. That it came out at 0 is in part luck, as 0 was chosen between ends of -0.6 and +1.1.

**Cross attention, +0.9.** The sign was right, the size 1.4 to the latent scores on core 3 (54.82 from the values' start, for 53.46), and 1.6 beside most cores of before (53.19). The early start (0.8 forecast, 0.83 measured) and the stand ahead of the fourth copy (0.8, 0.93) are as forecast. The last exponential is 0.85 late for 0.3 to 0.6. The release is not as forecast: the first turning of outputs, 1.16 late, has no idle time for POOL's division, which ended at 198.10 while PE was still at its values; only the second, 1.36 late, is released by POOL (0.15). Both divisions late had been named as an end, +1.6.

**Latent attention, -0.3.** Right where the clock is as before: 21.08 for 21.32 (fillers_20).

**Half clock, +0.3.** Mis-sized: on core 3 the stretch at 0.50 grew from 10.24 to 17.07, and two steps of some 0.7 are about 1.5 (22.59 for fillers_20's 21.08); where it is 13.7 long it cost one. The ends 0 and 1.7 held it. In sum the attentions cost 2.2 on core 3 (2.6 by the last layer's first experts) and 3.0 in the core median of attn_only, where the terms give 0.9.

**The rivals.** C (a late chunk 19) took place on one core of eight: 7.01 us of ACT, 3.29 of PE, and the clock at 0.50 from 113.77 to 117.18, values at 165.26. Its mechanism was right, its chance of 0.09 was per kernel and should have been per core. In smaller measure it is everywhere: on the other seven cores ACT stood 1.27 to 3.91 us for that chunk, a sign that the prediction had named as wrong, at 0.7 us of PE's time or less on each. B's terms for POOL and the clock came nearer to what was measured than the forecast's. D, the only one above 293, ends at about 298 by another mechanism than what happened; on core 3 the clock is 1.00 from the values to 222. A did not occur. None of them held DVE's own instruction taking five times as long, and so slower had 0.05.

**The account.** Core 4 against core 3 of before: values 172.77 for 167.22, +5.5; from there to the end 125.7 for 123.6, +2.1; outside the span 2.1 for 1.7, +0.5: 8.1 of the 8.2. Without the lockout core 2 would have been last at 290.3, and the run near 292.5, which is what cross_consts_20b took (292.53, though beside a kernel before of 295.9).

## What to carry to other kernels

Where VectorE has a long instruction with two SBUF inputs and GpSimd a run of its own on SBUF, GpSimd's pauses are part of the schedule: at chunk 22 the traced meetings with a pause of POOL's took 2.28 to 2.82 us, those without one 2.39 to 11.43. Before filling such pauses, look up in the trace what the long instruction took with and without one, on all cores. On eight cores the slowest counts, so an event that hits one core in three or four sets nearly every run; a forecast has to be made for the worst core, and a profile of one run is eight samples of it. When a change moves several things and loses, move them one at a time: one number here turned +1.8% into -1.0%.

## What the runs showed of the hardware that was not expected

- **The lockout.** One VectorE subtraction of 128x2048 took 11.43 us behind eight GpSimd subtractions of 1.12 us each. Five traced cores have 11.41 to 11.43 and two of late_request 10.73 and 10.75; by their spans 10 of 28 cores had it. On the cores that got in, the same order took 2.28 to 3.28. A one-element memset between GpSimd's instructions did not end it (8.82). It did not appear with the two engines alone.
- **A granted clock of 0.81** for 160 us, on pairs of cores (0 and 1, and 4 and 5, in the profile of stream_only, with 2 and 3, 6 and 7 not touched): 17 of 24 pairs in stream_only, 11 of 32 in stream_20, 0 of 24 in stream_20_bare. The time was some 310 us. 0 of 24 was measured on another chip than the other two. The Trainium skill (TensorE: Matmul & The Clock Gate, "Seeing it yourself") tells of a peak-current limit at 13/16, which is 0.81, that takes a whole die. The level agrees with this case, the extent does not in these runs: here it is a pair. In the runs timed together with pause it was wider: in the trace of cross_consts_20 all four cores of die 0 have a stretch of 15.2 us at 0.81, and the four of die 1 have several, of the same lengths within a pair (first 10.4 on cores 4 and 5, 9.8 on 6 and 7).
